# One slot list for a pair of tiles, a core's own rows taken from the shared table, and fewer signals on VectorE in a graph attention kernel

## The diff under test

1. **Shared slots.** A group of two tiles gets one list of slots for each partition: 24 instead of 2 x 16. The cells of the first tile are raised by SECOND = 8192 so that they sort first; MAX8 and MATCH_REPLACE8 run over the columns of both tiles together. The tag is taken off again for the index, and `others` hides from each tile the slots of the other. Gathers go by group (6 instead of 9), into four buffers instead of five. The second tile of a pair sums over all used slots; the first sums only over its own, in a scratch tile `weighted` of 12 rows, 12 slots at a time.
2. **Own rows in the table.** The host reorders the nodes for each core so that the own light rows are the last 8 of the 64 column tiles. `own_rows` takes them, scaled, out of the staged rows in one instruction; only the heavy tile keeps a unit of its own. The rows for the residual are loaded later (`own 0` behind `load 2`).
3. **Fewer signals.** Where several instructions stand between two waits, only the last one raises `vchain`. The separate increments ahead of `take_keys` and behind MATCH_REPLACE8 and the last MAX8 go.
4. **Orders.** Roots come in three batches instead of five, `hold 3` replaces `hold 4`, the heavy mask and its packing come earlier, `need 1` comes straight behind `decode 1`, `expy 0` comes two masks earlier, and some others move by a place or two.

The diff, cut to its core:

```diff
-SLOTS = [24, 32, 16, 16, 16, 16]
+SLOTS = [24, 32, 24, 24, 24, 16]
-GBUFS = 5
+GBUFS = 4
+WEIGHTED = 12
+SECOND = N
-SUM_ENDS = {24: (8, 12, 16, 24), 32: (12, 16, 20, 24, 32), 16: (6, 8, 10, 12, 16)}
+SUM_ENDS = {24: (6, 8, 10, 12, 14, 16, 24), 32: (12, 14, 16, 20, 24, 32), 16: (6, 8, 10, 12, 16)}
-BATCHES = [(0, 1), (2, 3), (4,), (5,), (6,)]
+BATCHES = [(0, 1), (2, 3), (4, 5)]
 VECTOR_ORDER (from tile 3 on)
-    keys 2, need 1, keys 3, weights 0, decode 2, need 2, add 0, dots 1, scores 1, neg 0, keys 4,
-    elu 0, weights 1, keys 5, add 1, dots 2, neg 1, decode 3, dots 3, scores 2, weights 2, need 3, keys 6, add 2,
-    elu 1, add 3, neg 2, keys 7, elu 2, decode 4, dots 4, dots 5, scores 3, need 4, weights 3, keys 8, decode 5, add 4,
-    need 5, dots 6, add 5, neg 3, dots 7, scores 4, weights 4, elu 3, add 6, add 7, neg 4, dots 8, scores 5, elu 4,
-    weights 5, add 8, neg 5, elu 5
+    keys 2, weights 0, keys 3, decode 2, need 2, add 0, scores 1, neg 0, keys 4, elu 0, weights 1, add 1, neg 1,
+    keys 5, elu 1, decode 3, scores 2, need 3, weights 2, keys 6, add 2, add 3, neg 2, keys 7, elu 2, decode 4,
+    scores 3, need 4, weights 3, add 4, add 5, neg 3, keys 8, elu 3, decode 5, scores 4, need 5, weights 4,
+    add 6, add 7, scores 5, weights 5, neg 4, add 8, neg 5, elu 4, elu 5
-SYNC_ORDER = ... nodes 5, own 0, heavy 0, load 1, hold 4, load 2, load 3, ...
+SYNC_ORDER = ... nodes 5, spread 0, heavy 0, load 1, hold 3, load 2, own 0, load 3, ...
 def own_rows(_):
+    nc.vector.tensor_tensor(h_own[:, 1:, :], own[:, :, 0:D], own[:, :, ROOT:ROOT + 1].to_broadcast([P, LIGHT, D]),
+                            ALU.mult).then_inc(own_ready, 1)
 def gather_rows(n):                      # was by tile t
+    if n >= GBUFS:
+        pool.wait_ge(added, GROUPS[n - GBUFS][-1] + 1)
     pool.indirect_dma_start(out=G[b][:, k, :], ..., in_offset=...(ap=idx[:, n, k:k + 1], axis=0), ...)
 def decode(n):
+    if T == 2:
+        nc.vector.tensor_scalar(cells[:, 0, :], cells[:, 0, :], float(SECOND), None, ALU.add)
     for k in range(0, S, 8):
-        for i in range(T):
-            o.then(nc.vector.max(top[:, i, k:k + 8], flat[i]))
+        last = nc.vector.max(top[:, k:k + 8], all_columns)
-        o.settle(apart=True)
+        o.settle(apart=k + 8 < S)
         if k + 8 < S:
-            for i in range(T):
-                o.then(nc.vector.match_replace(out=flat[i], ...))
-            o.settle(apart=True)
+            o.then(nc.vector.match_replace(out=all_columns, ...))
+            o.settle()
+    if T == 2:
+        nc.vector.tensor_scalar(others[:, n, 0, ss], top[:, ss], float(EXP_OFF + SECOND), float(PEN), ALU.is_lt, ALU.mult)
+        nc.vector.tensor_scalar(others[:, n, 1, ss], top[:, ss], float(EXP_OFF + SECOND), float(PEN), ALU.is_ge, ALU.mult)
 def add_rows(t):
+    to, most = (rows, S) if i + 1 == len(GROUPS[n]) else (weighted, WEIGHTED)
     def sum_of(slots):
+        for k0 in range(0, slots, most):
+            left_over = min(slots - k0, most)
+            nc.vector.tensor_tensor(to[:, 0:left_over, 0:D], rows[:, k0:k0 + left_over, 0:D], wts..., ALU.mult)
+            # halves added onto each other as before, in `to`
```

More of the change, by code:

```diff
@@ L102, in units_to @@
 def units_to(chunk):
-    return sum(1 for u in UNITS if u[0] < CHUNK_AT[chunk + 1])
+    return 1 + max(n for n, u in enumerate(UNITS) if u[0] < CHUNK_AT[chunk + 1])
 def spread_ranges():
@@ L112, in spread_ranges @@
         row, part = row + rows, part + rows * spread
+OWN_BUFFER = next(b for b in range(GBUFS) if sum(BUF_SLOTS[:b]) <= OWN_AT and NT <= sum(BUF_SLOTS[:b + 1]))
 def pair_of(tile):
     return (0, 2, 1)[tile % 3]
-VECTOR_ORDER = """chunk 0, chunk 1, variance 0, chunk 2, chunk 3, root 0, chunk 4, variance 1, chunk 5, root 1, variance 2,
-    variance 3, root 2, own 0, variance 4, root 3, keys 0, root 4, own_scores 0, decode 0, need 0, keys 1, decode 1,
-    dots 0, scores 0, keys 2, need 1, keys 3, weights 0, decode 2, need 2, add 0, dots 1, scores 1, neg 0, keys 4,
-    elu 0, weights 1, keys 5, add 1, dots 2, neg 1, decode 3, dots 3, scores 2, weights 2, need 3, keys 6, add 2,
-    elu 1, add 3, neg 2, keys 7, elu 2, decode 4, dots 4, dots 5, scores 3, need 4, weights 3, keys 8, decode 5, add 4,
-    need 5, dots 6, add 5, neg 3, dots 7, scores 4, weights 4, elu 3, add 6, add 7, neg 4, dots 8, scores 5, elu 4,
-    weights 5, add 8, neg 5, elu 5"""
@@ L142 @@
 POOL_ORDER = """table 0, table 1, table 2, table 3, table 4, table 5, gather 0, gather 1, gather 2, gather 3, gather 4,
-    gather 5, gather 6, gather 7, gather 8"""
-SYNC_ORDER = """nodes 0, weights 0, nodes 1, nodes 2, nodes 3, nodes 4, nodes 5, own 0, heavy 0, load 1, hold 4, load 2, load 3, load 4, load 5,
+    gather 5"""
+SYNC_ORDER = """nodes 0, weights 0, nodes 1, nodes 2, nodes 3, nodes 4, nodes 5, spread 0, heavy 0, load 1, hold 3, load 2, own 0, load 3, load 4, load 5,
     load 6, load 7, load 8, store 0, store 1, store 2, store 3, store 4, store 5"""
@@ L541, in store @@
                                  out_sb[:, tiles_of(n), :]).then_inc(out_stored[n], 16)
-            in_order(SYNC_ORDER, {"weights": weights, "hold": hold, "nodes": nodes, "heavy": load_heavy, "own": load_own, "load": load, "store": store})
+            in_order(SYNC_ORDER, {"weights": weights, "hold": hold, "nodes": nodes, "heavy": load_heavy, "spread": load_spread, "own": load_own, "load": load, "store": store})
             for n in range(len(GROUPS)):
@@ L849, in scores_stage @@
+                o.then(nc.vector.scalar_tensor_tensor(xm[:, ss], pen[:, n, T - 1, ss], BIG / PEN, dh[:, ss, 0], ALU.mult, ALU.add))
                 o.settle()
+                if T == 2:
+                    o.then(nc.vector.scalar_tensor_tensor(by_tile(no_own[:, b, ks], n), others[:, n, :, ss], BIG / PEN,
+                                                          no_h[:, ss].unsqueeze(1).to_broadcast([P, T, S]), ALU.mult, ALU.add))
+                    o.settle()
+                none = no_own[:, b, :] if T == 2 else no_h
@@ L1280, in heavy_repeated, with tiles_of_core, node_order @@
     return np.concatenate([np.repeat(m[row:row + rows], wide, axis=0) for row, rows, _, wide in spread_ranges()])
+def tiles_of_core(core):
+    blocks = core_blocks(core)
+    blocks = [blocks[b] for b in BLOCK_OF_TILE]
+    return [np.concatenate([np.arange(r, r + n), np.arange(r, r + P - n)]) for r, n in blocks]
+def node_order(core):
+    own = tiles_of_core(core)
+    for tile, block in enumerate(BLOCK_OF_TILE):
+        n = core_blocks(core)[block][1]
+        if n < P:
+            own[tile] = np.concatenate([own[tile][:n], np.arange(core, _FIRST, NCORES)])
+    others = np.setdiff1d(np.arange(N), np.concatenate(own))
+    return np.concatenate([others.reshape(P, OWN_AT), np.stack(own, axis=1)], axis=1).reshape(-1)
 _NC = {}
@@ L1290 @@
     x, adj, w, a = (np.ascontiguousarray(m) for m in (x, adj, L0_gnn_W, L0_gnn_a))
-    def tiles(m, core):
-        return [np.concatenate([m[r:r + n], m[r:r + P - n]]) for r, n in core_blocks(core)]
     if "nc" not in _NC:
@@ L1315 @@
         out[core:_FIRST:NCORES] = own[:HEAVY]
-        for i, (r, n) in enumerate(core_blocks(core)):
+        for i, block in enumerate(BLOCK_OF_TILE):
+            r, n = core_blocks(core)[block]
             out[r:r + n] = own[HEAVY + i * P:HEAVY + i * P + n]
```

292 lines of the change are left out of this document (169 added, 123 removed).

## What the kernel has to compute

```python
h0 = max(layernorm(x), 0)
h  = h0 @ W
e  = leaky_relu((h @ a_src)[:, None] + (h @ a_dst)[None, :], 0.2)
valid = (adj > 0) & (h.sum(axis=1) != 0)[None, :]
att = softmax(where(valid, e, -1e9), axis=1);  att = where(valid, att, 0)
L, top = valid.sum(axis=1), att.max(axis=1)
attention = where(att >= 1e-4, att, 0) * L[:, None];  attention = where(top > 1e-4, attention, 0)
out = x + elu(h + attention @ h)
```

## Where the time went without the edit

| | us |
|---|---|
| median of 3 runs | 226.81 (217.86 to 238.71) |
| the profiled execution, its own time | 216.67 |
| its slowest core (3), first to last instruction | 214.8 |
| core 0; shortest core (5) | 210.5; 196.5 |

### One profiled run, no edit

One profiled execution on the slowest core, in us unless ns is written; L12 is line 12 of the kernel. 1 busy time (PEld: TensorE's weight loads), 2 busy tenths in 40 slices (PEclk: granted clock), 3 DMA queues, 4 the chain that ended last, 5 costly groups with the idle time before them and its releaser, 6 DMA issues.

```text
span 214.8 us, 2044 instructions; the slowest of 8 cores (196.5 to 214.8 us)
## 1 busy us (share of the span) xinstructions
PE 92.3 (43%) x388; PEld 47.9 (22%) x388; DVE 134.4 (63%) x567; ACT 100.7 (47%) x132; POOL 105.9 (49%) x141
## 2 busy tenths in 40 slices
PE   0599987785653008698071006229208510000000
PEld 0489976551111002132030001013002200000000
DVE  1799999558885025382731017988884877667870
ACT  5759889874734636756520009079149100010100
POOL 8700202000577774277877750017875477877000
PEclk9999999969585555758859555858955555555555
DMA  5999999988999999999999997994111000111000
GB/s 112 283 275 322 322 361 330 388 299 274 316 287 296 337 345 296 338 335 342 318 325 335 319 348 252 307 253 135 21 30 27 18 13 14 17 23 30 21 5 23
DMA packets 12026, 46.68 MB, mean 217 GB/s; under 512 B 3045, under 2 KB 5793, under 8 KB 7780
## 3 DMA queue, kind: packets, MB, share of 16 engines
q1 hardware_dynamic: 8356, 40.00, 57.8%
q0 software_dynamic: 3648, 6.47, 10.6%
HBM read 45.48 MB, written 4.86 MB: 234 GB/s over the span
## 4 chain that ended last, share of the span: by engine, by line
DVE 45%; issue 19%; another core or an unknown queue 10%; PE 10%; DMA 4%; POOL 3%; POOLq 3%; ACT 2%; DVEq 2%; SPq 1%; ACTq 0%
DVE bn L774 6%; DVE gathered_rows L919 6%; PE bank L1175 6%; DVE gathered_rows L912 5%; DVE gathered_rows L786 4%; POOL gathered_rows L632 3%; DVE V L960 3%; DMA gathered_rows<-x 3%; POOLq L639 2%; DVE top L992 2%; PE bank L1148 1%; DVE cand L1001 1%; DVEq L440 1%; DVE cand L986 1%
## 5 line engine op out<-in xcount | busy, mean ns | idle before, releaser
L632 POOL DMA_INDIRECT gathered_rows<-table,idx x89 | 93.1, 1047 | 63.1 <-issue 28.9
L676 ACT ACTIVATE mask_ring<-adj_ring,neg_half 128x2048 bf16<-128x2048 int32 x33 | 64.9, 1996 | 21.0 <-issue 10.2
L1175 PE MATMUL bank<-mask_ring,pack_w 128*128 128x512 bf16 x132 | 48.6, 518 | 6.6 <-issue 5.9
L1148 PE MATMUL bank<-w_cat,uT 128*128 128x131 f32 x146 | 24.3, 311 | 3.1 <-ACT uT L685 2.8
L1175 PEld LDWEIGHTS bank<-mask_ring,pack_w 128*128 128x128 bf16 x132 | 14.6, 121 | 36.4 <-issue 30.5
L1148 PEld LDWEIGHTS bank<-w_cat,uT 128*128 128x128 f32 x146 | 21.5, 220 | 4.6 <-ACT uT L685 4.2
L713 ACT ACTIVATE expy<-negy 128x256 f32<-128x256 f32 (+2 forms) x6 | 2.2, 362 | 40.0 <-issue 29.4
L1174 PE MATMUL bank<-cell_no,cell_w 3*128 3x512 bf16 x18 | 9.2, 513 | 26.7 <-issue 26.7
L705 ACT ACTIVATE q<-e,neg_max 128x16 f32<-128x16 f32 (+2 forms) x9 | 2.8, 307 | 36.2 <-issue 24.5
L960 DVE MAX8 V<-bank 128x8 f32<-128x64 f32 (+2 forms) x68 | 14.9, 290 | 4.4 <-PE bank L1175 3.2
L912 DVE TENSOR_TENSOR gathered_rows<-gathered_rows,wts 128x1024 f32<-128x1024 f32 (+4 forms) x9 | 13.7, 1525 | 5.7 <-issue 3.9
(11 more groups left out here) (124 smaller groups left out, 112.0 us busy)
## 6 DMA issues: line engine op xcount, KB each, us to landing
adj_ring<-adj SPq DMA_DIRECT2D x32, 1024.0 KB
table<-gathered_rows POOLq DMA_DIRECT2D x5, 792.0 KB, 10.8
gathered_rows<-x SPq DMA_DIRECT2D x5, 768.0 KB, 12.1
gathered_rows<-table,idx POOLq DMA_INDIRECT x89
adj_ring<-adj_heavy SPq DMA_DIRECT2D x1, 1024.0 KB
x_own<-x_rows SPq DMA_DIRECT2D x1, 576.0 KB, 17.3
out<-u_own SPq DMA_DIRECT2D x3, 128.0 KB, 1.8
table<-gathered_rows POOLq DMA_DIRECT2D x1, 264.0 KB, 8.2
```

The source lines that it names most:

```text
L632: pool.indirect_dma_start(out=G[b][:, k, :], out_offset=None, in_=table[:, :], in_offset=bass.IndirectOffsetOnAxis(ap=idx[:, t, k:k + 1], ...
L676: nc.scalar.activation(mask_ring[:, r, :], adj_ring[:, r, :], ACT.Sign, bias=neg_half[:, 0:1]).then_inc(act_mask if t else heavy_mask_read ...
L1148: last = nc.tensor.matmul(h_ps[m % 2][:, i, :], uT[:, m % 2, i * P:(i + 1) * P], w_cat[:, :], start=True, stop=True)
L1175: last = nc.tensor.matmul(bank, pack_w[:, bit, :], of_bank(cells, bk), start=False, stop=(t == 0 or c == QUARTERS - 1) and k == QC // CELL ...
```

## On the chip

Faster: a run takes 3.6% less time than it did.

The changed kernel takes 210.73 us as a median (209.68 to 214.5, four runs), the kernel before in the same comparison 222.75 us (217.86 to 238.71). Two of the four runs before and one after were in a slower state, some per cent longer, and are left out of the ratio, which is 0.964 (210.4 us against 218.3), 95% interval 0.954 to 0.974: faster. The profiled execution takes 211.27 us, against 216.67.

What follows compares the result with a forecast made beforehand. POOL's gathers set the pace, VectorE second with 17 us to spare; afterwards VectorE would. Waits and earlier start less added work gave core 4 8 us, core 6 4; 6 off 216.67 gave 210.7 profiled, 220.5 median, range 209 to 233.

Steps and rivals of the forecast that it cites:

- the 2.8%: Whole kernel: the 6 us taken off the profiled 216.67, applied as a share to the median 226.81, giving 220.5 us.
- Gathers: POOL: 72 to 85 gathers instead of 80 to 89; the median core saves 9, or 11.4 us.
- Work on VectorE: Weighted sums and pair decodes: 4.3 us more for sums on core 4 (8.6 on core 6), 4.8 for three decodes.
- Branches: Test chains ahead of three sums over many slots: 0.3 us more each, 0.9 us; bounds 0 and 2.2.
- Where decode 2 starts: VectorE of core 4: earlier by 2.1 us from moving `weights 0` and 1 us from `hold 3`.
- The waits: VectorE of core 4 after `decode 2`: 4.87 us for `expy 0` and 10.2 us for gathers go; 17.4 of slack in all.
- the signs that I had named for being wrong: POOL without idle between groups, VectorE still waiting for it, `keys 3` ending later, or die spans differing by other than 11 us.
- the 8 us forecast for core 4: Core 4's last VectorE instruction: 194.1 us less waits and earlier start, plus added work, gives 186.1.
- On die 0 the unexplained waits stay; as VectorE has no slack, they count in full: VectorE waits on die 0 that no record ends were to remain, fully on the path; 6 us off the profile.
- The rule on instruction fetch: Unrolled sums grow from four or five variants to six or seven; by it the unexplained waits would grow, against the change.
- Full saving: Rival: gathers still decide, core 3 saves 11.4 us; 205.3 in the profile, 215 as a median; chance 17%.
- Slower: Rival: one more unexplained wait, like that of 10.74 us, without slack; 222.7 profiled, 233 median; chance 18%.

Runs made afterwards that it cites:

- The run with hold 4: The changed kernel with hold 4 put back in the place of hold 3: 210.49 us, 0.954 of the kernel before.
- a drain at every sixth: The changed kernel plus an unrolled sum over 18 slots, with POOL waiting after every six gathers of a group until all have landed: 234.86 us.
- 50 dead sums: The changed kernel plus an unrolled sum over 18 slots, with some 50 unrolled sums added that no core takes: 215.03 us, against 215.5 without them.
- first and third set: Two groups of experiments, each on its own chip: parts of the change (kernel before 220.71 us), and gathers delaying signals (kernel before 223.33 us).
- that of the second: The chip of the experiments that tried own rows and orders apart, the 18-slot sum and the dead sums; kernel before 226.5 us.

## Review

### Why the prediction was right in its total and wrong in its parts

*The profiled time* was forecast at 210.7 us and is 211.3. *The median* was forecast at 220.5 and is 210.7, inside the range: the 2.8% were taken off a median of 226.81 that held the long runs of the kernel before, and the changed kernel spreads by 2% instead of 9%. The forecast had no term for that. As a ratio, 0.972 was forecast and 0.964 measured.

*Gathers: right.* The counts are 73, 71, 73, 80, 72, 77, 85, 77 as counted; POOL of core 4 waits for indices as said (3.4 to 7.5 us before its groups 3 to 5, and 10.8 before group 2), but in cores 0, 2 and 6 not before group 3, and the first gather comes at 51.9 to 54.9 us (51 to 55 forecast).

*Work on VectorE: right.* A sum of 24 slots takes 3.36 + 4.00 + 0.29 = 7.7 us (7.6 forecast), `decode 3` 5.6 (5.9), 16 and 12 slots as before.

*Branches: too small at the exits named.* 1.33 us at two exits of core 4, 1.18 in core 6, against 0.74 in the earlier trace rows: 0.6 us more, not 0.3; three of these are 1.8 us, inside the bound of 2.2. Over all exits ahead of sums in cores 0, 1 and 4 the mean is 0.71 us before and 0.95 after, so the 0.3 fits the mean.

*Where decode 2 starts: wrong.* 3.1 us were to come from `weights 0` and `hold 3`. `keys 3` began at 88.06 us, 1.7 later than before, because its adjacency came later. The mask of the last quarter of tile 3 in core 4, before and after:

```profile
79.96 1.99 ACT L676 ACTIVATE mask_ring<-adj_ring,neg_half 128x2048 bf16<-128x2048 int32 x1
```

```profile
84.08 2.00 ACT L701 ACTIVATE mask_ring<-adj_ring,neg_half 128x2048 bf16<-128x2048 int32 x1 [1.12 <-DMA adj_ring<-adj]
```

`own 0` (0.5 MB, an estimate of 1.6 us at the 330 GB/s of this stretch) now stands between the loads of tiles 2 and 3, which I had called neutral. It would be part of these 4.1 us; it was not moved back by itself, so it is argued, and the rest stays open. So `decode 2` began only 0.3 us earlier in all. The last MAX8 of `keys 3` ended at 89.7 us, outside the 85 to 88. The run with hold 4 shows that hold 3 brings the adjacency no earlier.

*The waits: half wrong.* The wait for `expy 0` and most of the 10.2 us for gathers went as forecast. But 2.17 us for rows came back, and 2.12 for the packing of tile 7, and cores 0, 2 and 6 wait 5 to 7 us for rows: one of the signs that I had named for being wrong. From 90 us on VectorE of core 4 is busy 81.91 of 103.2 us, 79% (72.98 of 104 before, 70%) and not above 90%. With 2.8 us of start, 4.3 of new waits, and the exits, the 8 us forecast for core 4 became 0.9, and core 6 got 1.7 us longer instead of 4 shorter.

*"On die 0 the unexplained waits stay; as VectorE has no slack, they count in full": the step that failed.* They did not stay: behind 110 us they fell from 10, 4, 4 and 20 us to 4, 2, 0 and 0. The total came out right by luck: a gain on the quiet cores, which did not come, was replaced by one of 6 us on the waiting die, which the forecast ruled out. The runs show in its place: the delays hang on POOL's runs of gathers (a drain at every sixth removes them all); they were mostly behind 110 us, and the kernels with the new orders have them mostly ahead of it, at 84 to 94 us in the changed kernel. There VectorE and TensorE wait for the adjacency too, which absorbs a part: `decode 2` of cores 2 and 3 still begins 2.1 and 4.2 us later than before. Behind 110 us POOL now mostly stops for indices between the groups. That the shift is due to the early `need 1` and to POOL as a follower fits the rows of the table, but `need 1` was not moved by itself, and a run of 30 gathers from 100.5 us on left core 2 of the changed kernel without a late wait; so it is argued and not shown.

*The rule on instruction fetch.* The row: exits of the branches grew from 0.74 to 1.33 us, and with some 50 dead sums one grew from 1.11 to 1.82 us. The Trainium skill (Runtime: NRT & Kernel Launch, section Instruction fetch mechanics) lets a taken branch wait for the page of its target where that is not among the two in the window. By it these exits are in part such stalls, and the trace agrees so far as some of them grow with the code, by 0.7 us at most. The long waits of the earlier trace rows are not: the drain, which adds no branch, removes them, dead code leaves them about as they are (the copy 2.2 to 13.2 us late without it, 3.3 to 16.8 with it), and in core 0 of the kernel before, between 165 and 175 us, where four of the eight lie, no packet of the instruction queues is recorded.

*The rivals.* Full saving gave 205.3 in the profile, which took 211.27: VectorE's added work found no room, so it is out. "Slower" hung on one more wait on a core without slack; it has its mechanism right (such waits depend on the program) and its sign wrong.

### What to carry over

When two dies running one program differ at the same clock, look for a signal that was sent and not seen: the end of the producer's instruction beside the start of the consumer's. If the lateness is there on one die only and ends a few microseconds after the last gather of a run, the length of unbroken runs of indirect DMAs is a cost beside their sum, and a handshake that is placed behind a pause of POOL mostly escapes it. Compare the quickest runs as well as the medians: a kernel whose runs spread by 9% can gain by being delayed less often. Check a sum of savings by core: a total that comes out right can be made of two wrong halves.

### What the runs showed of the hardware

- Signals that TensorE and VectorE send are late on the four cores of one die while POOL issues gathers 1.27 us apart or just behind such a run. The latest is 18.4 us late. On the other die none is. Draining after six gathers makes the copy's lateness 0.03 to 0.04 us on both. Which die it is differs by chip: die 0 in the first comparison and on the chips of the first and third set, die 1 on that of the second. What passes between a gather and a signal, and why on one die, stays open.
- ScalarE's signals were not late on either die (none of 340 on the waiting die by over 0.02 us), and VectorE's waits for gathered rows ended 0.3 to 0.4 us behind the last DMA packet on both.
- POOL itself doesn't slow down meanwhile: its gathers keep their 1.27 us.
- A gather lands 6.5 us after its issue while the adjacency streams and 2.5 us after it later on (quiet die). A drain therefore costs POOL 5 to 7 us each time in the loaded stretch.
